# The last chunk's tower in two halves without fillers, and every other piece's rounded rows held in PSUM as well

### What does this kernel compute?

```python
e = jnp.stack([tbl_f[ids[:, f]] for f in range(32)], axis=1)      # 512 x 32 x 256, float32
dots = jnp.einsum('bnd,bmd->bnm', e, e)
z = dots[:, iu, ju]                                               # i < j: 496 products
h = jnp.concatenate([z, dense_ctx], axis=1)                       # 512 x 512
h = jnp.maximum(h @ W_top1 + b_top1, 0.0)                         # 512 -> 512
h = jnp.maximum(h @ W_top2 + b_top2, 0.0)                         # 512 -> 256
y = h @ W_top3                                                    # 256 -> 1
```

### What was edited?

The last chunk's tower is done in two passes of 64 samples (`PASSES = 5`). The first takes groups 12 and 13: its flips come in group 14, its transposes at the end of group 14, its first layer within group 15, its second after the last products, its third between the last pass's transposes. The second pass takes groups 14 and 15. In both, each product of a layer is two matmuls of 64 output rows and 64 columns (`layer_block`); the flips, the packing of pairs and the transposes still take the whole chunk. The fillers of groups 14 and 15 and the six after the last products are taken out.

For every odd piece of the lookups ScalarE writes the rounded rows once more, to PSUM, and VectorE's subtraction reads them there. To free the banks, the ids of only two tables are spread over PSUM at a time, so that four of the six spreads follow a lookup (two before), and the transposes of the dense features come after the lookups, not after the fourth. VectorE's copy of the small ids no longer waits for `spread_ready`.

```diff
     KEEP_WARM = 7
-    FILLERS = 6
     UNIT_FILLERS = 4
...
-    PACKS = ((6, 0), (10, 0), (12, 3))
-    FIRSTS = (((6, 1), (6, 2), (6, 3)), ((10, 1), (10, 2), (10, 3)), ((13, 0), (13, 1), (13, 2)))
-    FIRST_STEPS = (0, 1, 3, 4)
+    PACKS = ((6, 0), (10, 0), (12, 3), (14, 3))
+    FIRSTS = (((6, 1), (6, 2), (6, 3)), ((10, 1), (10, 2), (10, 3)), ((13, 0), (13, 1), (13, 2)), ((15, 0), (15, 1)))
+    FIRST_STEPS = ((0, 1, 3, 4),) * 3 + ((0, 2, 4),)
     SECONDS = ((7, 2), (11, 2), (14, 0))
     THIRDS = ((8, 2), (12, 0), (14, 2))
-    FLIPS = (5, 9, 12)
+    FLIPS = (5, 9, 12, 14)
+
+    PASSES = 5
...
 
-            bank = (turned[:, 0, 0, :], turned[:, 0, 1, :], p1[:, :, :].rearrange("p n b -> p (n b)"),
-                    spare[:, :, :].rearrange("p n b -> p (n b)"))[k % SMALL]
-            return bank[0:VP, :]
+            return turned[0:VP, 0, k % 2, :]
+
+        def rounded_bank(piece):
+
+            return (p1, spare)[piece // 2 % 2][0:VP, 0:KD, :].rearrange("p k d -> p (k d)")
...
+        def chunk_of(c):
+
+            return min(c, CHUNKS - 1)
+
+        def groups_of(c):
+
+            return (GPC, 2 * GPC, 3 * GPC, 3 * GPC + GPC // 2, GROUPS)[c]
+
+        def width(c):
+            return P if c < CHUNKS - 1 else HP
+
+        def its_columns(c, x):
+
+            if c < CHUNKS - 1:
+                return x
+            t0 = (c - CHUNKS + 1) * HALF_TILES
+            return x.rearrange("p k (n t) -> p k n t", n=FPG)[:, :, :, t0:t0 + HALF_TILES]
+
+        def into_columns(c, x):
+            return x if c < CHUNKS - 1 else x[:, :, 0:HP].rearrange("p k (n t) -> p k n t", n=FPG)
+
+        def y_of(c):
+
+            if c < CHUNKS - 1:
+                return ordered(y[:, c * P:(c + 1) * P])
+            return ordered(y[:, (CHUNKS - 1) * P + (c - CHUNKS + 1) * HP:(CHUNKS - 1) * P + (c - CHUNKS + 2) * HP])
...
         def packed_block(c, k):
-            return both[:, c, k * P:(k + 1) * P]
+            return both[:, chunk_of(c), k * P:(k + 1) * P]
 
         def last_pack(k):
-            return (p1[:, k, :], spare[:, k, :])[k // 2]
+            return (gram[:, 0, :, :].rearrange("p (k t) b -> p k (t b)", k=K1), spare)[k // 2][:, k, :]
 
         def last_p1(n):
-            return turned[:, n // 2, n % 2, 0:P]
+            return turned[:, n // 2, n % 2, 0:HP]
 
         def last_p2(n):
-            return gram[:, n, 0:2, :].rearrange("p t b -> p (t b)")
-
-        last_p3 = p1[0:1, 0, :]
+            return (p1[:, 0, 0:HP], gram[:, 1, 0, 0:HP])[n]
+
+        last_p3 = spare[0:1, 0, 0:HP]
...
+            def layer_block(c, to, w, n, its, first, last):
+
+                if c < CHUNKS - 1:
+                    return nc.tensor.matmul(to, w[:, n * P:(n + 1) * P], its, start=first, stop=last)
+                for m in range(2):
+                    done = nc.tensor.matmul(to[m * HP:(m + 1) * HP, :], w[:, n * P + m * HP:n * P + (m + 1) * HP], its,
+                                            start=first, stop=last)
+                return done
...
                     pe.wait_ge(packed_act, c + 1)
                     pe.wait_ge(weights_in, 16 * WEIGHT_DMAS)
                 for n in range(n0, n1):
                     for k in range(K1):
-                        last = nc.tensor.matmul(p1[:, n, :], w1_sb[:, k, n * P:(n + 1) * P], packed[:, k, :],
-                                                start=(k == 0), stop=(k == K1 - 1))
+                        last = layer_block(c, p1[:, n, 0:width(c)], w1_sb[:, k, :], n, packed[:, k, 0:width(c)],
+                                           k == 0, k == K1 - 1)
...
-            for k in range(SMALL):
+            for k in range(2):
                 spread_ids(k)
             for _ in range(KEEP_WARM):
                 nc.tensor.matmul(gram[:, 0, 0:4, :].rearrange("p t b -> p (t b)"), warm[:, 0:P], warm[:, :],
                                  start=True, stop=True)
             for k in range(LOOKUPS):
                 look_up(k)
-                if k < LOOKUPS - SMALL:
+                if k + 2 == SMALL:
                     pe.wait_ge(ids_lanes_ready, len(EXTRA) + 1)
-                    spread_ids(SMALL + k)
-                if k == 3:
-                    pe.wait_ge(ident_in, 16)
-                    pe.wait_ge(dense_ordered, 1)
-                    for c in range(CHUNKS):
-                        last = nc.tensor.transpose(p1[:, c, 0:ND], dense_turn[:, c, :], ident[0:ND, 0:ND])
-                    last.then_inc(dense_turned, 1)
+                if k + 2 < LOOKUPS:
+                    spread_ids(k + 2)
+            pe.wait_ge(ident_in, 16)
+            pe.wait_ge(dense_ordered, 1)
+            for c in range(CHUNKS):
+                last = nc.tensor.transpose(p1[:, c, 0:ND], dense_turn[:, c, :], ident[0:ND, 0:ND])
+            last.then_inc(dense_turned, 1)
             for g in range(GROUPS):
                 units = units_of(g)
                 if g > LATE:
                     multiply(g - 1, 0, TPG)
                 for n, i in enumerate(units):
                     turn(g // 2, i)
-                    if g == 0 and n or (g, n) in ((GROUPS - 2, 1), (GROUPS - 2, 2), (GROUPS - 1, 0)):
+                    if g == 0 and n:
                         keep_warm(UNIT_FILLERS)
                     if 0 < g <= LATE:
                         multiply(g - 1, TPG * n // len(units), TPG * (n + 1) // len(units))
-                    for c in range(CHUNKS - 1):
+                    for c in range(PASSES - 1):
                         if (g, n) == PACKS[c]:
                             pack(c)
                         if (g, n) in FIRSTS[c]:
                             step = FIRSTS[c].index((g, n))
-                            first_layer(c, FIRST_STEPS[step], FIRST_STEPS[step + 1])
+                            first_layer(c, FIRST_STEPS[c][step], FIRST_STEPS[c][step + 1])
+                    for c in range(CHUNKS - 1):
                         if (g, n) == SECONDS[c]:
                             second_layer(c)
                         if (g, n) == THIRDS[c]:
                             third_layer(c)
             multiply(GROUPS - 1, 0, TPG)
-            keep_warm(FILLERS)
-            c = CHUNKS - 1
-            pe.wait_ge(y_ready, c)
+            second_layer(PASSES - 2)
+            c = PASSES - 1
+            pe.wait_ge(sums_act, GROUPS)
+            pe.wait_ge(sums_dve, GROUPS)
             for k in range(K1):
                 if k % 2 == 0:
                     pe.wait_ge(both_ready, c + 1 + k // 2)
                 last = nc.tensor.transpose(last_pack(k), packed_block(c, k), ident[:, :])
                 if k % 2:
                     last.then_inc(pack_done, 1)
+                if k == 1:
+                    third_layer(PASSES - 2)
             for k in range(K1):
                 pe.wait_ge((packed_act, packed_dve)[k // 2], (c + 1, 1)[k // 2])
                 for n in range(N1):
-                    last = nc.tensor.matmul(last_p1(n), w1_sb[:, k, n * P:(n + 1) * P], packed[:, k, :],
-                                            start=(k == 0), stop=(k == K1 - 1))
+                    last = layer_block(c, last_p1(n), w1_sb[:, k, :], n, packed[:, k, 0:HP], k == 0, k == K1 - 1)
                     if k == K1 - 1:
                         last.then_inc(p1_done, 1)
+            pe.wait_ge(y_ready, c)
             for k in range(N1):
                 pe.wait_ge((h1_ready, h1_dve)[k % 2], (c + k // 2 + 1, k // 2 + 1)[k % 2])
                 for n in range(N2):
-                    last = nc.tensor.matmul(last_p2(n), w2_sb[:, k, n * P:(n + 1) * P], h1[:, k, :],
-                                            start=(k == 0), stop=(k == N1 - 1))
+                    last = layer_block(c, last_p2(n), w2_sb[:, k, :], n, h1[:, k, 0:HP], k == 0, k == N1 - 1)
                     if k == N1 - 1:
                         last.then_inc(p2_done, 1)
             for k in range(N2):
                 pe.wait_ge((h2_ready, h2_dve)[k], (c + 1, 1)[k])
-                last = nc.tensor.matmul(last_p3, w3_sb[:, k:k + 1], h2[:, k, :], start=(k == 0), stop=(k == N2 - 1))
+                last = nc.tensor.matmul(last_p3, w3_sb[:, k:k + 1], h2[:, k, 0:HP],
+                                        start=(k == 0), stop=(k == N2 - 1))
             last.then_inc(p3_done, 1)
...
                     if piece >= HOT_SLOTS:
                         act.wait_ge(small_used, piece - HOT_SLOTS + 1)
-                    copy(small_hi[:, piece % HOT_SLOTS, :], small_sb[:, k, v, :]).then_inc(small_rounded, 1)
+                    rounded = copy(small_hi[:, piece % HOT_SLOTS, :], small_sb[:, k, v, :])
+                    if v % 2:
+                        if piece >= 4:
+                            act.wait_ge(small_split, piece - 3)
+                        rounded = copy(rounded_bank(piece).bitcast(F32R), small_sb[:, k, v, :])
+                    rounded.then_inc(small_rounded, 1)
                     if k and v in (LOOKUP_LAG, LOOKUP_LAG + 2):
```

(83 more changed lines are left out.)

### What does the profiler show before the change?

One profiled execution on the slowest core, in us unless ns is written; L12 is line 12 of the kernel. 1 busy time (PEld: TensorE's weight loads), 2 busy tenths in 40 slices (PEclk: granted clock), 3 DMA queues, 4 the chain that ended last, 5 costly groups with the idle time before them and its releaser, 6 DMA issues.

```text
span 153.2 us, 5890 instructions
## 1 busy us (share of the span) xinstructions
PE 142.8 (93%) x2359; PEld 116.1 (76%) x2359; DVE 92.7 (61%) x205; ACT 77.4 (51%) x205; POOL 100.6 (66%) x107
## 2 busy tenths in 40 slices
PE   5899999999999999999999999999995999788694
PEld 4588666876686667888888888879893998767592
DVE  1799999999999965566692223952409041223711
ACT  5244766766575616667674245771617154254110
POOL 0777777777777777777777777777777777720000
PEclk9999999999999999999999999999999599999999
DMA  3899999999997897544334333343344333320000
GB/s 68 252 221 217 228 239 227 251 234 246 258 245 202 208 200 182 167 116 116 109 113 115 105 108 109 104 117 105 111 112 113 111 110 108 116 77 4 4 0 5
DMA packets 9805, 21.96 MB, mean 143 GB/s; under 512 B 3530, under 2 KB 4302, under 8 KB 9699
## 3 DMA queue, kind: packets, MB, share of 16 engines
q0 software_dynamic: 4944, 13.51, 33.9%
q1 hardware_dynamic: 4233, 7.96, 21.7%
q10 hardware_dynamic: 600, 0.11, 0.4%
HBM read 21.56 MB, written 0.00 MB: 141 GB/s over the span
## 4 chain that ended last, share of the span: by engine, by line
PE 87%; ACT 5%; DVE 3%; issue 2%; ACTq 1%; DVEq 0%
PE gram L418 16%; PE turned L418 15%; PE gram L472 14%; PE turned L443 12%; PE p L498 8%; PE gram L478 6%; PE p L507 4%; ACT front L595 3%; PE turned L576 2%; PE spare L520 2%; PE turned L408 1%; DVE front L776 1%; PE gram L530 1%; PE gram L583 1%; PE p L514 1%
## 5 line engine op out<-in xcount | busy, mean ns | idle before, releaser
L396 POOL DMA_INDIRECT rows<-tables,idx x95 | 92.6, 975 | 32.1 <-issue 27.7
L758 DVE COPY front<-turned 128x256 f32<-128x256 f32 (+1 forms) x56 | 22.3, 401 | 30.1 <-PE turned L443 28.1
L595 ACT ACTIVATE front<-turned 128x256 f32<-128x256 f32 (+1 forms) x56 | 21.6, 390 | 26.9 <-PE turned L443 25.6
L595 ACT ACTIVATE small_hi<-front 125x256 fp32r<-125x256 f32 x48 | 19.8, 424 | 16.3 <-PE turned L418 8.6
L443 PE MATMUL turned<-ident,rows 64*128 64x64 f32 x412 | 24.5, 236 | 1.0 <-ACT front L595 0.9
L739 DVE TENSOR_SCALAR one_hot<-turned,small_rows_sb 125x512 fp32r<-125x512 f32 x32 | 23.7, 740 | 1.0 <-PE turned L408 1.0
L472 PE MATMUL gram<-front 128*64 128x64 f32 x576 | 24.0, 236 | 0.0
L443 PEld LDWEIGHTS turned<-ident,rows 64*128 64x128 f32 x412 | 17.1, 138 | 6.5 <-ACT front L595 1.8
L472 PEld LDWEIGHTS gram<-front 128*64 128x64 f32 x576 | 20.4, 147 | 1.9 <-issue 0.2
L748 DVE TENSOR_TENSOR small_lo<-front,small_hi 125x256 fp32r<-125x256 f32 x48 | 19.7, 410 | 0.0
L418 PE MATMUL gram<-one_hot,small_hi 125*128 125x512 f32 x48 | 16.7, 428 | 0.0
(11 more groups left out here) (72 smaller groups left out, 143.0 us busy)
## 6 DMA issues: line engine op xcount, KB each, us to landing
front<-small_tables SPq DMA_DIRECT2D x6, 448.0 KB, 16.0
sp_rows<-tables SPq DMA_DIRECT2D x128, 1.0 KB
front<-tables SPq DMA_DIRECT2D x4, 448.0 KB, 30.6
rows<-tables,idx POOLq DMA_INDIRECT x95, 5.9
front<-small_tables SPq DMA_DIRECT2D x4, 224.0 KB, 5.0
w_sb<-w SPq DMA_DIRECT2D x1, 512.0 KB
w_sb<-w_pairs SPq DMA_DIRECT2D x9, 48.0 KB
front<-small_tables SPq DMA_DIRECT2D x4, 104.0 KB
```

Source lines behind the costliest of these rows:

```text
L396: pool.indirect_dma_start(rows[:, p % ROW_PAIRS, n, :], None, tables, bass.IndirectOffsetOnAxis(its, 0)).then_inc(row_in[p % ROW_PAIRS][n] ...
L595: return nc.scalar.activation(dst, src, ACT.Copy)
L758: nc.vector.tensor_copy(gathered_half(p, i, 1), turned_half(p, i, 1)).then_inc(parts_dve, 1)
```

### What were the times without the change?

| | |
|---|---|
| median of 3 runs | 154.44 us (153.63 to 156.54) |
| the profiled execution | 154.96 us, span 153.2 us |
| PE (TensorE) busy | 142.8 us, 93% of the span |
| DVE (VectorE) busy | 92.7 us, 61% |
| ACT (ScalarE) busy | 77.4 us, 51% |
| POOL (GpSimd) busy | 100.6 us, 66% |
| mean granted TensorE clock | 0.989 |
| share of PE in the chain that ended last | 87% |

### What was predicted before the run?

VectorE was taken to bound the lookups and TensorE the end. Lookups (+0.1 us), groups 14 and 15 and the tail summed to -0.1 to -2.5 us, centre -1.3: 153.1 us, range 150.8 to 155.8 us.

### What happened to the run time?

The kernel now needs 2.8% more time.

The changed kernel took 158.33 us (median of 4 runs, 157.75 to 159.13), the kernel before 154.4 us in the same comparison: 1.0275 times as long (95% interval 1.0194 to 1.0356). The profiled execution has a span of 155.9 us (153.2 before) and a mean granted clock of 0.967 (0.989); over the changed kernel's four runs it was 0.957 to 0.967.

What follows compares the result with a forecast made beforehand.

Steps and rivals of the forecast that it cites:

- the sum for groups 14 and 15: Last groups, TensorE the limit: fillers out -2.0 us, four transposes +0.9 us, first layer +1.7 to +2.7 us.
- The piece itself: First layer of the half pass in groups 14 and 15: 32 matmuls of 64 x 64, 54 to 83 ns each.
- The tail: After the last products: shorter first and second layers, narrower third layer and copies, together -1.8 to -3.2 us.
- The way to slower: Tail: without fillers granted clock halves, some 5 us of TensorE work doubles, about 158.5 us; over 2% slower: 0.11.
- The lookups: VectorE never rests: PSUM subtractions about +0.4 us, dropped wait starts the stream about 0.3 us earlier; net +0.1 us.
- the 0.02 us: Lookups: at most this much more fixed cost for each of 24 VectorE subtractions reading PSUM, about +0.4 us.

### Why was the prediction wrong?

**The main cause.** The prediction had the time go down by 1.3 us, to 153.1 us; it went up to 158.33 us. In the last products of group 15 TensorE ran out of instructions: nothing started from 142.01 to 144.61 us, until the next 16 KB packet of its instruction queue (141.92 to 143.08 us) had come. 1.2 us later the granted clock fell to half for 6.8 us, and the tail (from the last copy of group 15's products to the end) took 9.4 us, where the same tail took 7.3 and 7.5 us at the full clock in the changed kernel with 86 instructions put in early and in the one with group 15's products in wide tiles (64 x 64). That is 2.6 and about 2.0 us, together 4.6 of the 5.2 us by which the forecast was off. The change brings this about by adding instructions where TensorE already gets through them fastest: in group 15 it has two more runs of 64 matmuls and weight loads, from products cut in two, right ahead of the 256 of the narrow products, and the fillers, few instructions that each take long, are gone.

**What shows it.** With only group 15's products in tiles of 64 x 64, 128 instructions fewer, the changed kernel went from 1.0275 to 1.015 of before; the same edit made the kernel before slower, 1.014. So the loss that goes with those instructions is estimated at 2.6% or 4 us (1.0275 + 0.014 - 1.015). The three intervals, 0.5 to 0.8% each way, leave it between about 2 and 6 us, and the 1.014 is not the price of the tiles alone, as in that kernel's profile the clock was half for 3.4 us of the tail. By this estimate the halves would have been worth about nothing without the loss. The place of the stop follows the count of instructions and not the work. Counting TensorE's instructions from the start, the gaps stand behind numbers 3265 and 4033 before and 4801 after, 768 = 3 x 256 apart, and with 86 instructions put in before 62 us they were behind 4545 and 4801, in other instructions. In the ten profiled kernels there are 18 such gaps of 0.38 to 2.60 us at ends of these blocks of 256, and each ended 1.2 to 1.6 us after the end of an instruction packet. The mean granted clock was lower in all four runs of the changed kernel (0.957 to 0.967) than in any run of it with group 15 in wide tiles (0.978 to 0.989) or with 86 instructions more (0.987 to 1.000).

The Trainium skill, "Runtime: NRT & Kernel Launch", section "Instruction fetch mechanics", says that an engine's instructions come in blocks of 16 KiB, 256 instructions, fetched while the one before is executed. On the size the traces agree: packets of 16,384 bytes, gaps a multiple of 256 rows apart. The same section calls the cost of a block's end "mostly hidden". At most ends it was here too, but it was 0.5 and 1.0 us at two ends in the kernel before and 2.6 us at one after, and the measurement decides.

**The step that failed** was the sum for groups 14 and 15, fillers out for 2.0 us and transposes and first layer in for 2.6 to 3.6 us, +0.6 to +1.6 us. It counted TensorE's time and put the supply of its instructions at nothing, though the trace of before had it, as two gaps that nothing released. The stretch grew by 3.2 us (11.56 to 14.76), 2.6 of them the stop. The rest, 0.6 us, is at the low end of the range; it is 1.6 us, the high end, if the 1.04 us gap that before had in this stretch is taken off. The piece itself was sized well: a matmul of 64 x 64 took 1.08/16 = 68 ns, forecast 54 to 83.

**The tail**: from the last products to the end -1.8 to -3.2 us was forecast. At the full clock, in those two kernels, it was -2.2 and -2.4 us (9.69 to 7.46 and 7.33). In the changed kernel it was -0.3 us, as the clock took the rest.

**The way to slower** that the prediction named, the granted clock falling to half in the tail, at 158.5 us, is near the measured time, but by luck: it counted 5 us for the clock and no stop, where the clock took about 2.0 us and the stop 2.6. (153.1 and 5 us are 158.1, not 158.5.) Its reason, the missing fillers, did not hold either. Without late fillers the clock stayed at 1.00 in the tail of three kernels, one with each layer product as a single matmul, one with 86 instructions more, one with group 15 in wide tiles; and with the six fillers after the last products put back it still fell behind the stop of 2.3 us, for half as long. It fell behind the stop of 2.3 to 2.6 us in all three kernels profiled that had it.

That idle time of TensorE brings the clock down is the likeliest reading, not a proven one. In the kernel before with group 15 in wide tiles the clock was half from 145.0 us, behind waits of 1.3 and 0.5 us for VectorE. And all ten traces have the same two gaps, 0.7 and 1.3 us between starts, the second ending between 118.2 and 124.3 us; about then the clock fell in six traces and stayed full in four. So idle time of that size alone does not decide it.

**The lookups**: +0.1 us forecast, 0.4 us more for subtractions (24 times 0.02 us is 0.48) and 0.3 us less at the start. They end 0.13 us earlier, a net figure near the forecast with neither term seen. VectorE starts a piece each 0.99 us whether it reads PSUM or SBUF (records of 0.44 us either way, so the 0.02 us did not show), and its first subtraction starts at 6.31 us (6.24 before), so neither the copies of ScalarE nor TensorE's earlier first matmul (6.79, not 8.15 us) counts. With the copies taken out alone the kernel was at 1.032 of before, not better than with them.

**Still open**: why a packet starts from 1.6 us before to 5.6 us after the entry of the block ahead of it, so that the size of a stop can't be foretold closely (it was 1.85 us after in the three traces with a stop of 2.3 to 2.6 us, and 0.3 us after in the one where the stop at the same place was 0.38 us); and how much of the remaining loss would go with a tail cut in another way.

### What carries over to other kernels?

Cutting matmuls into small tiles costs instructions as well as columns. Where TensorE gets through 256 instructions (a small fp32 matmul is four: two loads, two products) in less than about 4 us, look for "issue" gaps that nothing released and for a packet of the instruction queue beside them; all but one of the 18 gaps here stood behind a block used up in 1.8 to 3.7 us. Such a gap follows the count of instructions from the start of the program, so an edit far ahead can move it onto or off the critical path.

Before a half-width pass is split by output rows, measure both shapes: here a product of 64 columns by 128 rows cost 0.22 us, the same as one of 128 columns, and two tiles of 64 rows cost 0.135 us.

### What did the runs show of the hardware?

- TensorE's instructions came in packets of 16,384 bytes, 0.9 to 1.6 us each, about one block ahead of use; behind the 18 gaps the next block began 1.2 to 1.6 us after the packet's end.
- Behind stops of 2.6, 2.3 and 2.3 us the clock was half for 6.8, 6.8 and 3.4 us. Eight of the ten traces, before included, had a half-clock stretch of 3.4 us between 118 and 138 us, and the other two had one of 3.4 us from 144.4 and 145.0 us on.
- An fp32 matmul with 128 output rows took 0.22 us for 64 columns and for 128 (3.52/16 and 3.57/16); with 64 output rows and 64 columns it took 68 ns.
